# Softmax maxima's parts turned by a transposing DMA instead of TensorE, with SyncE's transfers in a new order

## The chip, the cores and the metric

The kernel runs on one core of a Trainium2 chip. The metric is the device time of one execution in microseconds, lower is better. A timing is the median of several runs. One execution is also taken by the hardware profiler, and all rows below come from that one.

Engines are named as in the profile: PE (TensorE) with PEld for its weight loads, ACT (ScalarE), DVE (VectorE), POOL (GpSimd) and SP (SyncE), which here only issues DMAs.

## What is computed

A block on x of shape (32, 256, 128): a layer norm, then attention with 16 heads of size 8 and a gated feed-forward layer side by side, both added to x.

```python
xn = _layernorm(x, axis=-1)
x = x + attn(xn) + ffn(xn)
# attn: q, k, v = xn @ w + b per head; softmax(q k^T / sqrt(8)) v; heads joined; @ wo.T + bo
# ffn:  mixes of each token with the one before it (mu_r, mu_k);
#       sigmoid(xr @ W_r.T) * (square(relu(xk @ W_k.T)) @ W_v.T)
```

## The kernel before, in words

A batch is 256 tokens, two tiles of 128 (`ST = 2`). Every engine runs `step(t, ...)` for t = -4 to 32; steps 4 to 27 are in a hardware loop of four. A step of PE, ACT and DVE goes through 16 units u = 0 to 15, one for each head. Step t works on several batches at once: `live(d)` says that batch t+d exists, `n(d)` is the count that a semaphore has once batch t+d is done, and `moved(d, m)` the same for m transfers of 16 each.

**Scores.** Queries and keys are split into three bf16 parts (h, m, l for high, middle, low), so that bf16 matmuls give scores of float32 precision. The parts are made by ACT (`qk_h`, L436), DVE (`qk_rest`, L523) and POOL (`qk_m` L368, `qk_l` L370) from projections that PE makes after u = 15 of the step before (`project`, L665 and L673). SP writes them to a DRAM buffer `spill` (L269 to L272 for h and m, L265 for l, five transfers) and reads them back in the layout that the matmuls want, in two halves of eight heads each (`load_ops(half, ...)`, L242, two transfers for each half, 192 KB each). `load_ops` waits in `after` (L194) for all five spills.

**Maxima and exponentials.** PE computes each head's scores twice: once to find the maximum over keys (L717, two units ahead, so units 14 and 15 serve the first two heads of batch t+2, and units 6 to 13 the second half of batch t+1), and once with the maxima subtracted in the matmul itself (L707), whose result ACT exponentiates (L454). DVE reduces the former to `neg_max` (L557). At u = 14 PE first needs the first half's operands of batch t+2 (`ops_in[0]`), at u = 6 the second half's of batch t+1.

**How the maxima get into the matmul.** POOL splits `neg_max` of one half into three bf16 parts, `max_parts` (`split_max`, L332 to L339: 128 tokens by 48 values). They have to lie across partitions, so PE transposes them, one transpose for each of the two token tiles (L639, at u = 1 for the second half of batch t and at u = 9 for the first half of batch t+1), into a corner of a PSUM bank `misc`. ACT copies them out into `shift` (L424). SP then copies `shift` into three rows of the operands for each of two row groups (`load_shift`, L257, two transfers of 6 KB). PE waits for these (`shift_in`) at u = 0 for the first half and at u = 8 for the second.

**SP's order in a step of before**: wait for x_bo and xn, load x of batch t+4; operands of the second half for t+1 (once exp unit 15 of t-1 has run); high parts of t+2; shift of the second half; middle parts; low parts; operands of the first half for t+2; shift of the first half for t+1; output of t-1 (once POOL has made y). SP's program is in order: an instruction that waits holds back all behind it.

The order of POOL in a step around the change: x_bo (L351), xn (L356), act_sq (L366), qk_m, qk_l, rest (L376), split_max(0), the token mix (L388 to L395), rstd (L402), y (L407), split_max(1).

Of the kernel before, what the change touches and what calls it, by code (L numbers as in the profile page):

```python
# [6 lines left out]
BF16 = mybir.dt.bfloat16  # L7
# [64 lines left out]
def split_attention_ffn_kernel(nc, x, weights, columns, bo, out):  # L72
# [4 lines left out]
    with ExitStack() as ctx:  # L77
# [14 lines left out]
        ident16 = sb("ident16", [P, P], BF16)  # L92
# [21 lines left out]
        max_parts = [sb(f"max_parts{i}", [P, ST, 2, 3, PR], BF16) for i in range(2)]  # L114
        shift = [sb(f"shift{i}", [2 * 3 * PR, S], BF16) for i in range(2)]
# [30 lines left out]
        def shift_in_bank(bank):  # L146
            return bank[0:2 * 3 * PR, 0:S // 2].bitcast(BF16)

# [22 lines left out]
        shift_psum = [sem(f"shift_psum{i}") for i in range(2)]  # L171
# [53 lines left out]
        def _(sp):  # L225
# [26 lines left out]
            def load_shift(half, p, count, before):  # L252

                after(sp, shift_done[half], count)
                after(sp, shift_in[half], before)
                for r in range(2):
                    sp.dma_start(ops[p][RG * r + KS:RG * r + KE, half, 0],  # L257
                                 shift[half][3 * PR * r:3 * PR * (r + 1), :]).then_inc(shift_in[half], 16)
# [14 lines left out]

            def step(t, c, n, moved, paired, quad, live):
# [36 lines left out]

            steps(sp, step, (2, SPILLS))
# [4 lines left out]
        def _(pool):  # L317
# [7 lines left out]
            def split_max(half, count, before):  # L325

                m, zero = neg_max[half], zeros[:, :, :, :]
                part = [max_parts[half][:, :, :, j, :] for j in range(3)]
                last_unit = HALF * (half + 1) - 1
                after(pool, max_done[last_unit], count)  # L330
                after(pool, shift_psum[half], before)
                nc.gpsimd.tensor_tensor(part[0], m[:, :, :, :], zero, ALU.add).then_inc(max_h[half], 1)  # L332
                pool.wait_ge(max_h[half], count)
                nc.gpsimd.tensor_tensor(max_rest[half][:, :, :, :], m[:, :, :, :], part[0],
                                        ALU.subtract).then_inc(max_rest1[half], 1)
                pool.wait_ge(max_rest1[half], count)
                nc.gpsimd.tensor_tensor(part[1], max_rest[half][:, :, :, :], zero, ALU.add).then_inc(max_m[half], 1)
                pool.wait_ge(max_m[half], count)
                nc.gpsimd.tensor_tensor(part[2], max_rest[half][:, :, :, :], part[1],  # L339
                                        ALU.subtract).then_inc(max_split[half], 1)  # L340

            def step(t, c, n, moved, paired, quad, live):
# [24 lines left out]
                if live(2) and live(1):  # L367
# [3 lines left out]
                                            ALU.subtract).then_inc(l_done, 1)  # L371
                if live(-1):
# [6 lines left out]
                if live(1):  # L379
                    split_max(0, n(1), n(0))  # L380
# [28 lines left out]
                if live(1):  # L409
                    split_max(1, n(1), n(0))  # L410

            steps(pool, step, (SPILLS,))

        @block.scalar
        def _(act):
# [4 lines left out]

            def move_shift(half, bank, count, before):
                act.wait_ge(shift_psum[half], count)
                after(act, shift_in[half], before)
                nc.scalar.copy(shift[half][:, :], shift_in_bank(bank)).then_inc(shift_done[half], 1)  # L424
# [14 lines left out]
            def step(t, c, n, moved, paired, quad, live):  # L439
# [8 lines left out]
                for u in range(H):  # L448
# [7 lines left out]
                    if u == 1 and live(0):  # L456
                        move_shift(1, near, n(0), moved(-1, 2))
# [20 lines left out]
                    if u == 9 and live(1):  # L478
                        move_shift(0, far, n(1), moved(0, 2))
# [16 lines left out]
            steps(act, step, (2, SPILLS))  # L496

        @block.vector
        def _(dve):
            for i in range(TURN):  # L500
                nc.vector.memset(xn_t[i][:, 0:1], 0.0)
            nc.vector.memset(zeros[:, :, :, :], 0.0)
            nc.vector.memset(eps[:, :], EPS)
# [5 lines left out]
            def fill_constants():  # L509
                nc.vector.tensor_scalar(w[:, W_VV, :], w[:, W_VV, :], 0.5, None, ALU.mult)  # L510
                nc.vector.tensor_copy(ident16[:, :], ident[:, :]).then_inc(consts_made, 1)
# [98 lines left out]
        def _(pe):  # L610
# [26 lines left out]
            def transpose_shift(half, bank):  # L637
                for st in range(ST):
                    last = nc.tensor.transpose(shift_in_bank(bank)[:, st * P:(st + 1) * P],  # L639
                                               max_parts[half][:, st].rearrange("p r j k -> p (r j k)"),  # L640
                                               ident16[:, :])
                last.then_inc(shift_psum[half], 1)

# [6 lines left out]
            def project(c, n, live):  # L650
# [8 lines left out]
                elif live(1):  # L659
                    pe.wait_ge(shift_done[0], n(1))  # L660
                elif live(2):
# [13 lines left out]
            def step(t, c, n, moved, paired, quad, live):  # L675
                p = c % 2
                near, far = misc[p], misc[1 - p]
                for u in range(H):
# [102 lines left out]
                    if u == 9 and live(1):  # L781
                        pe.wait_ge(max_split[0], n(1))
                        after(pe, att_t_done, n(-1))
                        after(pe, qk_rest_done[0], n(2))
                        if not live(0):
                            pe.wait_ge(consts_made, 2)
                        transpose_shift(0, far)
                    if u == 11 and live(1) and live(0):
                        pe.wait_ge(shift_done[0], n(1))
# [56 lines left out]
```

## Time and profile before

| | us |
|---|---|
| median of 3 runs | 469.37 |
| lowest and highest run | 468.3, 470.76 |
| profiled execution, device time | 468.32 |
| its span in the profile | 466.2 |
| PE busy | 449.2 |
| DVE busy | 400.7 |
| ACT busy | 394.1 |
| POOL busy | 366.5 |

Times in the rows are microseconds from the start of the span unless marked ns. In the timelines a row is a start, a duration, the engine, the line, the instruction, what it writes from what, and how many were merged. Instructions of an engine overlap in part, since they are pipelined. SP's rows are DMA issues: the time that the issue takes on SP, not the transfer; the time to landing stands in the DMA views.

### The profile page before, as it was taken

Reading aid. Unit: us, or ns where it says so; the run is one execution under the profiler, and the core shown is the slowest. Engines: PE = TensorE matmul, PEld = TensorE weight load, DVE = VectorE, ACT = ScalarE, POOL = GpSimd, SP = SyncE. Lnnn points to the kernel's source line nnn. Section 1 sums busy time; section 2 is a strip of 40 time slices with the busy share of each in tenths; the row PEclk is TensorE's granted clock in tenths of the full one; section 3 lists DMA queues with packets and bytes.
Section 4 is the critical chain, followed back from the end, with each engine's and each line's share of the span. In section 5 each row is a group of like instructions: output and inputs, shape, how many; then the busy total and the mean of one; then the engine's idle time right before and its main releaser. Section 6 shows DMA issues by size and latency. Waiting matters only on the chain.

```text
span 466.2 us, 15769 instructions
## 1 busy us (share of the span) xinstructions
PE 449.2 (96%) x5254; PEld 275.1 (59%) x5254; DVE 400.7 (86%) x824; ACT 394.1 (85%) x896; POOL 366.5 (79%) x674
## 2 busy tenths in 40 slices
PE   6689999999999999999999999999999999999996
PEld 5245666666656666556665666566656666666554
DVE  7578999999988999899999999899998999989831
ACT  2138899999988999989998999989998999989894
POOL 6667888888888988888888888888888888887321
PEclk9558999999999999999999999999999999999999
DMA  4533465545345545344554544355545444455100
GB/s 135 158 116 99 124 162 148 142 134 150 109 140 148 157 127 155 108 132 130 148 159 129 156 139 127 104 147 155 159 137 138 136 126 125 137 151 147 51 15 24
DMA packets 86061, 60.43 MB, mean 130 GB/s; under 512 B 6224, under 2 KB 73808, under 8 KB 86032
## 3 DMA queue, kind: packets, MB, share of 16 engines
q1 hardware_dynamic: 86032, 60.06, 45.0%
q8 instruction: 17, 0.28, 0.3%
q14 instruction: 12, 0.10, 0.1%
HBM read 29.89 MB, written 29.36 MB: 127 GB/s over the span
## 4 chain that ended last, share of the span: by engine, by line
PE 88%; DMA 3%; issue 2%; DVE 2%; ACT 2%; SPq 1%; ACTq 0%; DVEq 0%; POOL 0%
PE bank_val L631 26%; PE bank_exp L707 18%; PE bank_max L717 11%; PE misc L736 5%; PE misc L758 4%; PE misc L646 4%; PE misc L665 3%; PE misc L747 3%; PE misc L799 3%; PE misc L792 3%; PE misc L673 2%; PE misc L773 2%; PE misc L768 1%; DMA ops<-spill 1%; DVE neg_max L557 1%
## 5 line engine op out<-in xcount | busy, mean ns | idle before, releaser
L557 DVE TENSOR_REDUCE neg_max<-bank_max 128x2 f32<-128x512 f32 x512 | 327.9, 684 | 37.9 <-PE bank_max L717 32.8
L454 ACT ACTIVATE probs<-bank_exp 128x512 f32<-128x512 f32 x504 | 273.5, 597 | 27.4 <-PE bank_exp L707 25.3
L717 PE MATMUL bank_max<-ops 48*128 48x256 bf16 x1024 | 161.5, 278 | 0.0
L707 PE MATMUL bank_exp<-ops 51*128 51x256 bf16 x1008 | 156.0, 273 | 4.2 <-issue 2.1
L631 PE MATMUL bank_val<-probs,val 128*25 128x256 f32 x2048 | 136.8, 385 | 0.8 <-ACT probs L454 0.8
L707 PEld LDWEIGHTS bank_exp<-ops 51*128 51x128 bf16 x1008 | 74.7, 95 | 66.2 <-issue 51.5
L631 PEld LDWEIGHTS bank_val<-probs,val 128*25 128x25 f32 x2048 | 50.5, 103 | 52.2 <-issue 27.0
L717 PEld LDWEIGHTS bank_max<-ops 48*128 48x128 bf16 x1024 | 77.0, 96 | 5.7
L356 POOL TENSOR_SCALAR xn<-x_in,moments,rstd 128x128 f32<-128x128 f32 x62 | 49.3, 802 | 0.0
L395 POOL TENSOR_TENSOR mixed_x<-mixed_x,xn_t 128x512 f32<-128x512 f32 x32 | 40.7, 1273 | 2.5
L370 POOL TENSOR_TENSOR qk_l<-qk_rest,qk_m 128x512 bf16<-128x512 f32 x31 | 36.0, 1163 | 2.5
L523 DVE SCALAR_TENSOR_TENSOR qk_rest<-misc,col,qk_h 128x256 f32<-128x256 f32 x64 | 30.6, 479 | 6.2 <-ACT qk_h L436 6.2
L391 POOL TENSOR_TENSOR mixed_x<-dx,col 128x512 f32<-128x512 f32 x32 | 33.4, 1042 | 2.5
L436 ACT ACTIVATE qk_h<-misc,col 128x256 bf16<-128x256 f32 x64 | 27.2, 480 | 8.9 <-PE misc L665 7.0
L407 POOL TENSOR_TENSOR y<-projected,rest 128x256 f32<-128x256 f32 x31 | 22.6, 729 | 14.2 <-ACT projected L491 14.2
L366 POOL TENSOR_TENSOR act_sq<-act_r 128x256 f32<-128x256 f32 x32 | 19.6, 613 | 17.0 <-DVE qk_rest L523 17.0
L424 ACT COPY shift<-misc 24x256 bf16<-24x256 bf16 x64 | 23.2, 362 | 9.1 <-PE misc L639 2.5
L351 POOL TENSOR_TENSOR x_bo<-x_in,bo_all 128x256 f32<-128x256 f32 x32 | 23.2, 726 | 4.1 <-issue 3.9
L402 POOL TENSOR_TENSOR rstd<-var_eps,minus_half 128x2 f32<-128x2 f32 x32 | 22.8, 712 | 2.5
L646 PE MATMUL misc<-w,xn_t 128*128 128x128 f32 x128 | 23.1, 304 | 1.3 <-DVE qk_rest L523 1.3
L665 PE MATMUL misc<-xn_t,w 128*128 128x256 f32 x64 | 23.4, 449 | 1.0 <-ACT xn_t L472 1.0
L472 ACT COPY xn_t<-misc 128x256 f32<-128x256 f32 x32 | 12.0, 374 | 14.0 <-PE misc L768 13.9
(77 smaller groups left out, 627.9 us busy)
## 6 DMA issues: line engine op xcount, KB each, us to landing
ops<-spill SPq DMA_DIRECT2D x126, 192.0 KB, 3.4
spill<-qk_h SPq DMA_DIRECT2D x64, 192.0 KB, 3.3
spill<-qk_m SPq DMA_DIRECT2D x64, 128.0 KB, 1.9
x_in<-x SPq DMA_DIRECT2D x32, 128.0 KB, 2.2
spill<-qk_l SPq DMA_DIRECT2D x32, 128.0 KB, 1.8
y_out<-y SPq DMA_DIRECT2D x32, 128.0 KB, 1.9
ops<-shift SPq DMA_DIRECT2D x128, 6.0 KB
w<-weights SPq DMA_DIRECT2D x1, 448.0 KB, 3.0
```

What stands on the lines that cost most here:

```text
L356: last = nc.gpsimd.tensor_scalar(xn[:, i, :], x_in[(c + 3) % TURN][:, i, :], moments[:, i, 0:1], rstd[:, i:i + 1], ALU.subtract, ALU.mult)
L370: nc.gpsimd.tensor_tensor(qk_l[:, :, :], qk_rest[:, :, :], qk_m[:, :, :], ALU.subtract).then_inc(l_done, 1)
L391: nc.gpsimd.tensor_tensor(mix[:, :, :], dx[:, :].unsqueeze(1).broadcast_to([P, 2, S]), col[:, C_MUR:C_MUK + 1].unsqueeze(2).broadcast_to([ ...
L395: nc.gpsimd.tensor_tensor(mix[:, :, :], mix[:, :, :], prev.unsqueeze(1).broadcast_to([P, 2, S]), ALU.add).then_inc(mix_tokens_done, 1)
L454: nc.scalar.activation(probs[g % 2][:, u % G, :, :], exp_bank(u, live)[:, :, :], ACT.Exp, scale=SCALE).then_inc(exp_done[u], 1)
L523: nc.vector.scalar_tensor_tensor(out=qk_rest[:, a, :], in0=bank[:, 0:S], scalar=col[:, C_BQ + a:C_BQ + a + 1], in1=qk_h[:, a, :], op0=ALU. ...
L557: nc.vector.tensor_reduce(out=neg_max[hf][:, :, r, pr], in_=bank_max[MAX_BANK[v]][:, :, :], axis=AX_X, op=ALU.max, negate=True).then_inc(m ...
L631: last = nc.tensor.matmul(bank_val[SW * j:SW * j + MW, g // 2, :], weights[:, 0:MW] if fresh else weights[:, VW:VW + MW], probs[g % 2][:, ...
L646: last = nc.tensor.matmul(bank[:, i * D:(i + 1) * D], xn_t[c % TURN][:, 1 + i * P:1 + (i + 1) * P], w[:, W_V, :], start=True, stop=True)
L665: nc.tensor.matmul(far[:, 0:S], w[:, W_K, :], moving, start=True, stop=True).then_inc(qk_psum[1], 1)
L707: exp_mm = nc.tensor.matmul(exp_bank(u, live)[:, i, :], ops[p][rows, hf, 1, pr, i * P:(i + 1) * P], ops[p][rows, hf, 0, pr, :], start=True ...
L717: max_mm = nc.tensor.matmul(bank_max[MAX_BANK[v]][:, i, :], of[rows, max_hf, 0, max_pr, i * P:(i + 1) * P], of[rows, max_hf, 1, max_pr, :] ...
```

## The change

`max_parts` becomes a tile of 128 x 2 x 128 bf16 of which 48 columns of each 128 are used (the rest is cleared once by DVE), and `shift` one of the same size. The two PE transposes, the ACT copy and the semaphore between them (`shift_psum`) go. In their place SP issues one transposing DMA for each half, from SBUF to SBUF, and `load_shift` waits for that. On POOL, split_max(0) moves ahead of rest, and split_max waits for the last transposing transfer instead of PE's. The waits of PE for `max_split` and `shift_done` go with the transposes.

SP's new order in a step: operands of the second half for t+1; transpose of the second half's parts of t; high parts of t+2; shift of the second half; input x of t+4; middle parts and low parts of t+2; output of t-2 (was: of t-1, at the end); transpose of the first half's parts of t+1; operands of the first half for t+2; shift of the first half for t+1.

```diff
+            def transpose_shift(half, count, before):
+                sp.wait_ge(parts_zero, 1)
+                sp.wait_ge(max_split[half], count)
+                after(sp, shift_in[half], before)
+                sp.dma_start_transpose(shift[half][:, :, :], max_parts[half][:, :, :].rearrange("p n c -> p (n c)")).then_inc(
+                    shift_done[half], 16)
...
             def step(t, c, n, moved, paired, quad, live):
                 p = c % 2
-                if live(4) and live(0):
-
-                    sp.wait_ge(x_bo_done, n(0))
-                    sp.wait_ge(xn_done, n(0))
-                    load_x(t + 4, c)
                 if live(1):
 
                     after(sp, exp_scores[H - 1], n(-1))
                     load_ops(1, 1 - p, moved(1, SPILLS), moved(0, 2))
+                if live(0):
+                    transpose_shift(1, n(0), moved(-1, 2))
                 if live(2):
...
                     spill_part(p, "h", qk_h, h_done, n)
                 if live(0):
-                    load_shift(1, p, n(0), moved(-1, 2))
+                    load_shift(1, p, moved(0, 1), moved(-1, 2))
+                if live(4) and live(0):
+
+                    sp.wait_ge(x_bo_done, n(0))
+                    sp.wait_ge(xn_done, n(0))
+                    load_x(t + 4, c)
                 if live(2):
                     spill_part(p, "m", qk_m, (m_done, m_done), n)
                     spill_l(p, n)
-
+                if live(-2):
+                    store_y(t - 2, p, n(-2))
+                if live(1):
+                    transpose_shift(0, n(1), moved(0, 2))
+                if live(2):
                     after(sp, exp_scores[HALF - 1], n(0))
...
                 if live(1):
-                    load_shift(0, 1 - p, n(1), moved(0, 2))
-                if live(-1):
-
-                    sp.wait_ge(y_done, n(-1))
-                    sp.dma_start(out_dram[t - 1], y[1 - p][:, :].rearrange("p (n d) -> p n d", n=ST)).then_inc(
-                        out_done[1 - p], 16)
...
@@ POOL
                     pool.wait_ge(m_done, n(2))
                     nc.gpsimd.tensor_tensor(qk_l[:, :, :], qk_rest[:, :, :], qk_m[:, :, :],
                                             ALU.subtract).then_inc(l_done, 1)
+                if live(1):
+                    split_max(0, n(1), moved(0, 1))
                 if live(-1):
                     pool.wait_ge(ffn_done, n(-1))
...
-                if live(1):
-                    split_max(0, n(1), n(0))
...
@@ ACT
-                    if u == 1 and live(0):
-                        move_shift(1, near, n(0), moved(-1, 2))
...
-                    if u == 9 and live(1):
-                        move_shift(0, far, n(1), moved(0, 2))
...
@@ PE
-                    if u == 1 and live(0):
-                        pe.wait_ge(max_split[1], n(0))
+                    if u == 3 and live(0):
                         pe.wait_ge(act_r_done, n(0))
                         after(pe, qk_rest_done[1], n(2))
-                        transpose_shift(1, near)
-                    if u == 3 and live(0):
-                        pe.wait_ge(shift_done[1], n(0))
...
-                    if u == 9 and live(1):
-                        pe.wait_ge(max_split[0], n(1))
+                    if u == 11 and live(1) and live(0):
                         after(pe, att_t_done, n(-1))
                         after(pe, qk_rest_done[0], n(2))
-                        if not live(0):
-                            pe.wait_ge(consts_made, 2)
-                        transpose_shift(0, far)
-                    if u == 11 and live(1) and live(0):
-                        pe.wait_ge(shift_done[0], n(1))
                         project_values(c + 1, far)
```

## Rows read from the trace of the kernel before

**Rows 1.** The page: span and busy time by engine.
```profile
span 466.2 us, 15769 instructions
PE 449.2 (96%) x5254; PEld 275.1 (59%) x5254; DVE 400.7 (86%) x824; ACT 394.1 (85%) x896; POOL 366.5 (79%) x674
```

**Rows 2.** One batch: window, length; busy PE, PEld, DVE, ACT, POOL; clock, DMA share, GB/s.
```profile
200.00:213.26 13.26, 13.26 (x165) 8.27 (x164) 12.05 (x26) 12.21 (x29) 11.45 (x21) 1.00 0.52 146
```

**Rows 3.** PE's waits: for whom, us in total, times, longest.
```profile
PE bank_exp L712 <- DMA ops<-spill: 3.0, 2, 1.9
```

**Rows 4.** Timeline of PE over one batch: start, duration.
```profile
205.95 0.28 PE L717 MATMUL bank_max<-ops 48*128 48x256 bf16 x1
...
206.29 0.27 PE L707 MATMUL bank_exp<-ops 51*128 51x256 bf16 x1
...
207.55 0.28 PE L707 MATMUL bank_exp<-ops 51*128 51x256 bf16 x1
...
208.09 1.06 PE L631 MATMUL bank_val<-probs,val 128*25 128x256 f32 x16
...
209.18 0.28 PE L707 MATMUL bank_exp<-ops 51*128 51x256 bf16 x1
...
211.35 1.07 PE L631 MATMUL bank_val<-probs,val 128*25 128x256 f32 x16
212.35 0.28 PE L707 MATMUL bank_exp<-ops 51*128 51x256 bf16 x1
...
213.97 0.28 PE L707 MATMUL bank_exp<-ops 51*128 51x256 bf16 x1
...
219.21 0.28 PE L717 MATMUL bank_max<-ops 48*128 48x256 bf16 x1
...
220.81 0.28 PE L707 MATMUL bank_exp<-ops 51*128 51x256 bf16 x1
```

**Rows 5.** Timeline of SP's issues, some of two batches.
```profile
206.88 0.40 SPq L227 DMA_DIRECT2D x_in<-x  x1
207.39 0.87 SPq L242 DMA_DIRECT2D ops<-spill  x2
208.43 0.91 SPq L272 DMA_DIRECT2D spill<-qk_h  x2
...
211.25 0.93 SPq L272 DMA_DIRECT2D spill<-qk_m  x2
212.46 0.36 SPq L265 DMA_DIRECT2D spill<-qk_l  x1
214.33 0.80 SPq L242 DMA_DIRECT2D ops<-spill  x2
...
222.94 1.52 SPq L257 DMA_DIRECT2D ops<-shift  x2
```

**Rows 6.** SP's waits.
```profile
SPq L194 <- DMA spill<-qk_l: 48.5, 32, 2.9
```

**Rows 7.** Landings: the load issued at 201.6; the pair of 214.33; the page's qk_l; all L242.
```profile
DMA to landing us min/median/max: 3.6/3.6/3.6
DMA to landing us min/median/max: 3.0/3.2/3.3
...
spill<-qk_l SPq DMA_DIRECT2D x32, 128.0 KB, 1.8
...
DMA to landing us min/median/max: 2.9/3.4/5.2
```

**Rows 8.** Groups of PE and ACT instructions that the change removes: busy, mean ns, idle before.
```profile
L639 PE MATMUL misc<-ident,max_parts 128*24 128x128 bf16 x128 | 17.8, 221 | 0.0
L424 ACT COPY shift<-misc 24x256 bf16<-24x256 bf16 x64 | 23.2, 362 | 9.1 <-PE misc L639 2.5
```

**Rows 9.** Timeline of POOL: the last of `split_max`, half 1 then half 0.
```profile
207.13 0.22 POOL L339 TENSOR_TENSOR max_parts<-max_rest,max_parts 128x16 bf16<-128x16 f32 x1
...
213.97 0.22 POOL L339 TENSOR_TENSOR max_parts<-max_rest,max_parts 128x16 bf16<-128x16 f32 x1
```

More of the change, by code:

```diff
@@ L113, in split_attention_ffn_kernel @@
         zeros = sb("zeros", [P, ST, 2, PR])
-        max_parts = [sb(f"max_parts{i}", [P, ST, 2, 3, PR], BF16) for i in range(2)]
-        shift = [sb(f"shift{i}", [2 * 3 * PR, S], BF16) for i in range(2)]
+        max_parts = [sb(f"max_parts{i}", [P, ST, P], BF16) for i in range(2)]
+        shift = [sb(f"shift{i}", [P, ST, P], BF16) for i in range(2)]
         probs = [sb(f"probs{i}", [P, G, ST, S]) for i in range(2)]
@@ L170, in split_attention_ffn_kernel @@
         max_split = [sem(f"max_split{i}") for i in range(2)]
-        shift_psum = [sem(f"shift_psum{i}") for i in range(2)]
+        parts_zero = sem("parts_zero")
         shift_done = [sem(f"shift_done{i}") for i in range(2)]
@@ L250, in load_first_ops, with load_shift @@
                         sp.dma_start(ops[p][RG * r:RG * r + KS, 0, :, pairs], src).then_inc(landed, 16)
-            def load_shift(half, p, count, before):
-                after(sp, shift_done[half], count)
+            def transpose_shift(half, count, before):
[4 more added lines that the diff above has]
+                    shift_done[half], 16)
+            def load_shift(half, p, done, before):
+                sp.wait_ge(shift_done[half], done)
                 after(sp, shift_in[half], before)
@@ L257, in load_shift @@
                     sp.dma_start(ops[p][RG * r + KS:RG * r + KE, half, 0],
-                                 shift[half][3 * PR * r:3 * PR * (r + 1), :]).then_inc(shift_in[half], 16)
+                                 shift[half][3 * PR * r:3 * PR * (r + 1), :, :]).then_inc(shift_in[half], 16)
             def spill_l(p, n):
@@ L272, in spill_part, with store_y @@
                     sp.dma_start(dst, src).then_inc(spill_done, 16)
+            def store_y(b, parity, count):
+                sp.wait_ge(y_done, count)
+                sp.dma_start(out_dram[b], y[parity][:, :].rearrange("p (n d) -> p n d", n=ST)).then_inc(
+                    out_done[parity], 16)
             def step(t, c, n, moved, paired, quad, live):
                 p = c % 2
-                if live(4) and live(0):
-                    sp.wait_ge(x_bo_done, n(0))
-                    sp.wait_ge(xn_done, n(0))
-                    load_x(t + 4, c)
                 if live(1):
@@ L304, in step @@
                 if live(1):
-                    load_shift(0, 1 - p, n(1), moved(0, 2))
-                if live(-1):
-                    sp.wait_ge(y_done, n(-1))
-                    sp.dma_start(out_dram[t - 1], y[1 - p][:, :].rearrange("p (n d) -> p n d", n=ST)).then_inc(
-                        out_done[1 - p], 16)
-            steps(sp, step, (2, SPILLS))
+                    load_shift(0, 1 - p, moved(1, 1), moved(0, 2))
+                if live(-1) and not live(0):
+                    store_y(t - 1, 1 - p, n(-1))
+            steps(sp, step, (1, 2, SPILLS))
             for i in range(2):
@@ L327, in split_max @@
                 m, zero = neg_max[half], zeros[:, :, :, :]
-                part = [max_parts[half][:, :, :, j, :] for j in range(3)]
+                parts = max_parts[half][:, :, 0:2 * 3 * PR].rearrange("p n (r j k) -> p n r j k", r=2, j=3)
+                part = [parts[:, :, :, j, :] for j in range(3)]
                 last_unit = HALF * (half + 1) - 1
                 after(pool, max_done[last_unit], count)
-                after(pool, shift_psum[half], before)
+                after(pool, shift_done[half], before)
                 nc.gpsimd.tensor_tensor(part[0], m[:, :, :, :], zero, ALU.add).then_inc(max_h[half], 1)
@@ L409, in step @@
                 if live(1):
-                    split_max(1, n(1), n(0))
-            steps(pool, step, (SPILLS,))
+                    split_max(1, n(1), moved(0, 1))
+            steps(pool, step, (1, SPILLS))
         @block.scalar
@@ L419, in _ @@
             act.wait_ge(weights_in, 16 * N_WEIGHT_DMAS)
[L421 to L424, printed above, removed]
             def move_values(parity, bank, count):
@@ L494, in step @@
                         nc.scalar.activation(act_r[:, :], far[:, S:2 * S], ACT.Relu).then_inc(act_r_done, 1)
-            steps(act, step, (2, SPILLS))
+            steps(act, step, (SPILLS,))
         @block.vector
@@ L502, in _ @@
             nc.vector.memset(zeros[:, :, :, :], 0.0)
+            for i in range(2):
+                last = nc.vector.memset(max_parts[i][:, :, :], 0.0)
+            last.then_inc(parts_zero, 1)
             nc.vector.memset(eps[:, :], EPS)
@@ L635, in mix_values @@
                 last.then_inc(mix_psum[g], 1)
[L637 to L642, printed above, removed]
             def project_values(c, bank):
@@ L658, in project @@
                     after(pe, act_r_done, n(1))
-                elif live(1):
-                    pe.wait_ge(shift_done[0], n(1))
-                elif live(2):
+                elif live(2) and not live(1):
                     pe.wait_ge(val_done, n(2))
@@ L780, in step @@
                         mix_values(1, n(0), n(-1), p)
-                    if u == 9 and live(1):
-                        pe.wait_ge(max_split[0], n(1))
+                    if u == 11 and live(1) and live(0):
                         after(pe, att_t_done, n(-1))
                         after(pe, qk_rest_done[0], n(2))
-                        if not live(0):
-                            pe.wait_ge(consts_made, 2)
-                        transpose_shift(0, far)
-                    if u == 11 and live(1) and live(0):
-                        pe.wait_ge(shift_done[0], n(1))
                         project_values(c + 1, far)
```

4 lines of the change are left out of this document (removed).

## The prediction

> **What bounds the kernel now.** I read the page first: of a span of 466.2 us PE is busy for 449.2 [rows 1]. The window view of one batch in the middle says the same more sharply: in 13.26 us, at the upper level of the granted clock (1.00, 2.4 GHz), PE has no gap at all, while ACT, DVE and POOL stand at 12.21, 12.05 and 11.45 us [rows 2]. The list of what PE waited for is nearly empty: its longest entry is 3.0 us, at the start [rows 3]. So PE sets the pace, and a batch costs what PE's own instructions cost. The timeline of PE puts a batch's start (u = 0, its first L707) at 207.55 us and the next at 220.81, 13.26 us later [rows 4].
>
> The second thing to look at is SP, which the page does not count as busy. Its timeline shows that it issues nearly all the time in parts of the batch, in one fixed order, each issue blocking those behind it [rows 5]. PE hides this as long as every transfer lands before its use. The one with the least to spare is the operands' first half for batch t+2. In its list of waits SP stands longest, but for the output, at L194 for the landing of qk_l, 48.5 us in 32 waits [rows 6]: at once after it SP issues the two L242 loads (214.33). Their second lands 3.3 us after its issue, at 214.73 + 3.3 = 218.0, and PE wants it at u = 14, at 219.21 [rows 4, 7]. Slack 1.2 us. One batch earlier it was issued at 201.6 and took 3.6 (205.2) against a use at 205.95: slack 0.7 us [rows 4, 7]. This chain runs SP, spill, load, PE, and it is my main reason below.
>
> **The change part by part.** *PE loses four transposes per batch (two pairs).* A transpose lasts 221 ns in the groups [rows 8], but they overlap their neighbours, so I read the gap they make. With a pair: L631 starts at 208.09 and the next L707 at 209.18, 1.09 us. Without: L631 at 211.35, L707 at 212.35, 1.00 us [rows 4]. A pair costs 0.09 us, and x128 instructions are 64 pairs: 64 x 0.09 = 5.8 us. The batch becomes 13.26 - 0.18 = 13.08 us if PE stays the bound.
>
> The Trainium skill, "VectorE: DVE Perf Modes", section "The three transpose paths", puts a 128x128 bf16 transpose at 390 ns on TensorE and 1309 ns by DMA, and says to use TensorE where PSUM will do. By its 390 ns the four would cost 1.56 us a batch; the trace's 0.18 us decides, since they run in a pipeline.
>
> *ACT loses two shift copies* (362 ns each, x64, 23.2 us in all [rows 8]), 0.72 us per batch. ACT is beside the path (12.21 of 13.26), so this is worth nothing; it only adds slack. *PE's waits* on max_split and on shift_done go too, and they cost PE nothing before. *POOL* runs split_max(0) ahead of rest, which makes the first half's parts ready 0.7 us earlier (before, their last part started at 213.97 [rows 9]); two waits change their semaphore. *DVE* clears two small tiles once, and loses one copy: nothing, at the start and beside the first load.
>
> *SP gains two transposing transfers per batch and a new order.* No row shows such a transfer. Two numbers are unknown: H, how long one holds SP, and L, from its issue to its landing. Bounds for H: an ordinary single issue is 0.36 to 0.43 us (qk_l, half of an L242 pair); if it costs as much as two of the heavier ones, one for each 128 columns, it is an L257 pair, 1.5 us [rows 5]. I take 1.0, between them, as a transfer that reorders is nearer to the costly L257 than to the cheap ones. Bounds for L: 1.8 us, what qk_l takes [rows 7]; at the far end 4.2, the median operands load of 3.4 with 0.8 more for the reordering, and beyond it the 5.2 us of the slowest L242 [rows 7]. I take 3.0 for the second half's: it is issued some 0.6 us after the second operands load, on the same queue, and these land 3.3 to 3.6 us after issue [rows 7], so one that waits its turn behind them can't land much sooner than 3.0.
>
> Now the new order of SP, counted from e, the end of the last exp matmul of the batch before (206.29 + 0.27 = 206.56 [rows 4]):
> - operands, second half: issued at e + 0.1 (it waits for that matmul), next issue 208.43 - 207.39 = 1.04 later: e + 1.14.
> - transpose of half 1: its parts' last instruction starts at 207.13 and takes 0.22 [rows 9], e + 0.8, so it doesn't wait. Issued at e + 1.14, lands at e + 4.14.
> - high parts behind it: e + 1.14 + H + 1.0 = e + 3.1, hidden in L.
> - shift of half 1 must wait for the landing: e + 4.2; two issues, 1.52 and a small gap: e + 5.75.
> - input: 207.39 - 206.88 = 0.51: e + 6.26. It stood ahead of e before.
> - middle parts 0.93 and a gap of 0.1: e + 7.29. (Before they started at 211.25, e + 4.7, as soon as POOL had them.)
> - low parts issued at e + 7.3; before at 212.46, e + 5.9. Here the chain is 1.4 us late.
> - output 0.5 and transpose of half 0 (1.0) stand between; issue of the next operands at the later of the low parts' landing (214.33 - 212.46 = 1.87, so e + 9.2) and of these issues (7.3 + 0.46 + 0.51 + 1.0 + 0.1 = e + 9.4).
> - the second of them is issued 0.43 later and lands 3.45 after (mean of 3.3 and 3.6): e + 13.3. PE begins u = 14 then, and ends u = 15 0.61 us later (205.95 to 206.56 [rows 4]).
>
> That closes the loop: the next e is 13.9 us after this one, against 13.26 before and 13.08 that PE needs. The period is 9.9 + L + H (L of half 1's transfer, H of half 0's, and H not under 0.8, since the low parts' landing comes last then). PE, which had no gap, stalls at u = 14 for about 0.8 us. 30 batches load operands two ahead: 30 x (13.9 - 13.26) = 19.2 us. The start adds a little: PE already waits 3.0 us for operands there [rows 3], and the transpose of half 0 now stands ahead of that load: +0.9. Sum against the profiled execution's own 468.3 us (span 466.2 and 2.1 around it): 468.3 + 20.1 = 488.4. The median of the runs is 469.4, 1.1 higher, within the spread of 468.3 to 470.8. I forecast 488 us.
>
> The shift itself is less tight: the second of half 1 is issued at e + 5.0 and, with qk_l's 1.8, lands at e + 6.8; PE needs it at u = 8, at 213.97 = e + 7.4 [rows 4]. Half 0's transfer lands at e + 11.3, its second shift at 11.35 + 0.78 + 1.8 = e + 13.9, and its u = 0 is 1.0 after the next e (207.55 - 206.56), e + 14.9. The second half's operands come 0.7 us earlier than before, a gain on a wait that isn't there.
>
> **The rivals.** *Rival 1, the transposing transfer is as quick as a small plain one.* With L about 1.9 and H about 0.4, which counts as 0.8, the sum 9.9 + 2.7 is 12.6 us, under PE's 13.08. PE stays the bound and all 5.8 us come through: 462.5, or 463.6 by the median. It decides up to L + H = 3.2. For it: 64 KB in one transfer is half of qk_l's 128 KB, and DMA engines are busy for only 0.52 of this stretch [rows 2]. Against it: a whole queue of operands stands just ahead of it. The Trainium skill, "Advanced Engine Details and Errata", section "X-Bar Transpose (TRN2)", states that transposing DMAs are as fast as regular ones. By that rule this rival would hold; no row here shows it.
>
> *Rival 2, the two balance.* L + H near 3.3 gives a period of 13.2 us, and PE's gain is eaten by short stalls: 467 to 471.
>
> *Rival 3, the transfer is slow.* With L + H at 5 or more (its landing like the slowest L242's 5.2, which is in one queue with it) the period is 14.9 or more; at L = 3.64 the shift of half 1 also starts to miss u = 8 (7.41 - 1.14 - 0.05 - 0.78 - 1.8). Then 468.3 + 30 x 1.64 = 517 us and up.
>
> *Rival 4, the change doesn't free what it says:* PE's 0.09 us gaps stay since some other wait fills them; with fast transfers this gives 468 to 469, and it counts to rival 2's case.
>
> **How the numbers follow.** Forecast (slower, 476 to 506): 0.55. Rival 1 (faster): 0.30. Rivals 2 and 4 (within 0.5%, about what a measurement of this kernel can tell from no change): 0.08. Rival 3: 0.07. So faster 0.30, same 0.08, slower 0.62. The likeliest case's own range: L + H from 3.6 to 4.5 gives periods of 13.5 to 14.4, that is 476 to 503, with 3 us more for the spread of the runs. The range must reach down to rival 1, at 462, and leaves out rival 3.
>
> **What would show it.** Right: PE idle in each batch before u = 14 (L717 of v = 0), released by the DMA of ops<-spill, about 0.8 us; the period 13.9; qk_l's issue at e + 7.3 with no wait for POOL; SP waiting for the landing of the transpose ahead of L257. The transposes' gap of 0.09 us gone from PE in any case. Wrong: a PE without gaps and a period of 13.08 (L + H was under 3.2), or the wait at u = 8 instead (the shift, not the operands, was late), or a PE stall that goes with POOL or ACT.

## The result, and the profile after

The changed kernel takes 524.4 us (median of 4 runs, 521.2 to 526.5) against 469.4: a ratio of 1.117, with a 95% interval of 1.109 to 1.124. It is 55 us slower. I had forecast 488 with a range of 462 to 506. The direction and, as it turns out, the mechanism were right. The size was not: 19 us forecast, 55 measured, outside the range.

The page of the changed kernel: span, busy time, and the shares of the chain that ended last.

```profile
span 518.9 us, 15514 instructions
PE 450.9 (87%) x5126; PEld 264.2 (51%) x5126; DVE 402.9 (78%) x825; ACT 381.2 (73%) x832; POOL 367.0 (71%) x674
...
PE 51%; DMA 20%; issue 12%; SPq 8%; DVE 6%; ACT 2%; DVEq 0%; POOL 0%; ACTq 0%; POOLq 0%
```

PE is busy for as long as before [rows 1], though it has 128 instructions fewer, and the span is 52.7 us longer: PE now waits. (That it is busy for as long, with less to do, comes in part from two stretches at a lower granted clock, see below.) The chain has DMA (20%) and SP's queue (SPq, 8%) in it, which had 3% and 1% before.

What PE waited for (total, times, longest), and the same for SP and for one line of DVE:

```profile
PE bank_exp L704 <- issue: 41.6, 31, 2.6
PE bank_exp L704 <- DVE neg_max L563: 5.8, 15, 1.3
PE bank_exp L709 <- DMA ops<-spill: 5.4, 2, 3.5
...
SPq L239 <- PE bank_exp L704: 59.5, 30, 2.6
SPq L261 <- DMA shift<-max_parts: 34.1, 33, 2.4
...
DVE stats L583 <- DMA x_in<-x: 13.2, 23, 2.0
```

One wait of about 1.3 us in every batch makes 41.6 of the 52.7 us. "issue" means that the view found no releaser, so I looked up its place in the chain of waits:

```profile
216.02 1.38 issue
217.40 0.27 PE bank_exp L704
...
231.16 1.05 issue
232.21 0.27 PE bank_exp L704
```

Both stand behind the last L637 group of a batch with two more units to go (SP's wait for the last exp matmul ends at 218.05 and 232.86, 0.65 us after each): this is u = 14. What was late there shows in SP's timeline of the same batch, with the landings of its two transposing transfers and of the operands load behind them:

```profile
218.05 0.79 SPq L239 DMA_DIRECT2D ops<-spill  x2
218.94 1.21 SPq L253 DMA_TRANSPOSE shift<-max_parts  x1
220.31 0.98 SPq L276 DMA_DIRECT2D spill<-qk_h  x2
222.30 1.54 SPq L261 DMA_DIRECT2D ops<-shift  x2
224.11 0.40 SPq L224 DMA_DIRECT2D x_in<-x  x1
224.57 0.96 SPq L276 DMA_DIRECT2D spill<-qk_m  x2
225.58 0.50 SPq L269 DMA_DIRECT2D spill<-qk_l  x1
226.26 0.39 SPq L280 DMA_DIRECT2D y_out<-y  x1
226.76 1.21 SPq L253 DMA_TRANSPOSE shift<-max_parts  x1
228.07 0.98 SPq L239 DMA_DIRECT2D ops<-spill  x2
...
232.86 0.32 SPq L239 DMA_DIRECT2D ops<-spill  x1
```

```profile
L253 SPq DMA_TRANSPOSE shift<-max_parts x1: 1205/1205/1205, 218.9 to 218.9; - x1
...
DMA to landing us min/median/max: 3.3/3.3/3.3
...
L253 SPq DMA_TRANSPOSE shift<-max_parts x1: 1207/1207/1207, 226.8 to 226.8; - x1
...
DMA to landing us min/median/max: 2.3/2.3/2.3
...
L239 SPq DMA_DIRECT2D ops<-spill x2: 423/466/508, 228.1 to 228.6; - x2
...
DMA to landing us min/median/max: 3.3/3.4/3.5
```

The load of the first half's operands (ops<-spill at 228.07) is issued 10.0 us after the last exp matmul of the batch before, where it was 7.8 after it in the kernel before (214.33 - 206.56 [rows 5, 4]). The second of the pair lands 3.5 us after 228.6, at 232.1, and PE goes on at 232.21. The batch takes 232.86 - 218.05 = 14.81 us.

Below I give for each run the mean time of a batch in the middle, from eight batches (the issue of x_in, one per batch, from the 17th to the 25th of those in the steps). It is 13.39 us in the kernel before and 14.81 in the changed one. 30 times the difference is 43 us of the 55.

### The profile page after: what moved, and what is told of

Its sections match the earlier page's. It is cut to its first block, busy times and chain, and to the rows that moved or that the text cites. A ratio compares the mean times of both kernels' runs of the same rounds, so it can differ in the third digit from the quotient of the medians.

```text
span 518.9 us, 15514 instructions
## 1 busy us (share of the span) xinstructions
PE 450.9 (87%) x5126; PEld 264.2 (51%) x5126; DVE 402.9 (78%) x825; ACT 381.2 (73%) x832; POOL 367.0 (71%) x674
## 4 chain that ended last, share of the span: by engine, by line
PE 51%; DMA 20%; issue 12%; SPq 8%; DVE 6%; ACT 2%; DVEq 0%; POOL 0%; ACTq 0%; POOLq 0%
PE bank_val L637 15%; PE bank_exp L704 12%; DMA shift<-max_parts 11%; DMA x_in<-x 6%; PE bank_max L714 6%; SPq L261 4%; PE misc L645 4%; DVE neg_max L563 3%; PE misc L786 3%; PE misc L779 3%; SPq L239 3%; PE misc L729 2%; PE misc L751 2%; PE misc L740 2%; PE misc L662 1%
## 5 line engine op out<-in xcount | busy, mean ns | idle before, releaser
L704 PE MATMUL bank_exp<-ops 51*128 51x256 bf16 x1008 | 160.0, 273 | 52.9 <-issue 41.6
L714 PE MATMUL bank_max<-ops 48*128 48x256 bf16 x1024 | 165.7, 279 | 0.0
L637 PE MATMUL bank_val<-probs,val 128*25 128x256 f32 x2048 | 137.5, 386 | 0.8 <-ACT probs L462 0.8
L714 PEld LDWEIGHTS bank_max<-ops 48*128 48x128 bf16 x1024 | 75.0, 96 | 5.3
L637 PEld LDWEIGHTS bank_val<-probs,val 128*25 128x25 f32 x2048 | 50.6, 103 | 52.1 <-issue 27.0
L413 POOL TENSOR_TENSOR var_eps<-moments,eps 128x2 f32<-128x2 f32 x32 | 6.3, 197 | 28.2 <-DVE moments L595 28.2
L583 DVE BATCH_NORM_STATS2 stats<-x_in 128x6 f32<-128x128 f32 x64 | 15.5, 283 | 13.3 <-DMA x_in<-x 13.2
L345 POOL TENSOR_TENSOR max_parts<-neg_max,zeros 128x16 bf16<-128x16 f32 x64 | 14.2, 222 | 14.9 <-DVE neg_max L563 11.9
```

The lines of the kernel that those rows point to most:

```text
L637: last = nc.tensor.matmul(bank_val[SW * j:SW * j + MW, g // 2, :], weights[:, 0:MW] if fresh else weights[:, VW:VW + MW], probs[g % 2][:, ...
L704: exp_mm = nc.tensor.matmul(exp_bank(u, live)[:, i, :], ops[p][rows, hf, 1, pr, i * P:(i + 1) * P], ops[p][rows, hf, 0, pr, :], start=True ...
L714: max_mm = nc.tensor.matmul(bank_max[MAX_BANK[v]][:, i, :], of[rows, max_hf, 0, max_pr, i * P:(i + 1) * P], of[rows, max_hf, 1, max_pr, :] ...
```

## The experiments

All are compared with the kernel before, timed on the same chip (468 to 469 us in each set). Where no interval is given, it is one timing. The changed kernel was not timed again in these sets; its 524.4 us are those above.

**The order alone.** SP's new order in the kernel before, PE's transposes, ACT's copies and POOL's order kept. The diff is an excerpt, against the changed kernel: SP's side of half 1.

```diff
-                if live(0):
-                    transpose_shift(1, n(0), moved(-1, 2))
...
-                    load_shift(1, p, moved(0, 1), moved(-1, 2))
+                    load_shift(1, p, n(0), moved(-1, 2))
```

> The kernel before with PE's transposes kept and only SP's transfers in the new order. My theory (the loop through SP closes late because of the two transposing transfers) expects that without them low parts are issued 6.2 us after the end of the last exp matmul, the next operands land at 12.1, and PE wants them at 12.7: no stall, 469 us (467 to 471). The rival, that the new order itself is what costs (input x issued late, so that DVE waits for it at u = 7, and output and shift ahead of the operands), expects 480 us or more, with a DMA wait of DVE's bn_stats.

469.4 us, ratio 1.0007 (0.9989 to 1.0024), 13.37 us per batch. In its timeline the low parts go out 6.3 us after the operands' issue at 208.32, and the next operands as soon as these have landed:

```profile
214.63 0.49 SPq L265 DMA_DIRECT2D spill<-qk_l  x1
...
216.75 0.79 SPq L242 DMA_DIRECT2D ops<-spill  x2
```

The new order is harmless by itself. It does move the issue of the first half's operands, from 7.8 to 8.4 us after the last exp matmul, but the slack in front of u = 14 takes that.

**No transfers.** The changed kernel with both `sp.dma_start_transpose` left out; shift holds zeros, and `load_shift` waits for POOL's parts.

```diff
-                sp.wait_ge(shift_done[half], done)
+                sp.wait_ge(max_split[half], split)
```

> The changed kernel with both transposing transfers left out (shift holds zeros, so the maxima are not subtracted; load_shift waits for POOL's parts instead). Theory: PE is the bound again and keeps the 5.8 us that its 64 pairs of transposes took: 463.5 us (462 to 466). The rival, that something else in the change costs, leaves it above 475 us; that PE's gaps do not go leaves it at 469.

461.9 us, ratio 0.987 (0.984 to 0.989), 13.18 us per batch. PE waits for a DMA twice, at the start, as before [rows 3]. The page's busy time:

```profile
PE 441.2 (96%) x5126; PEld 262.7 (57%) x5126; DVE 400.6 (87%) x827; ACT 377.3 (82%) x832; POOL 366.2 (80%) x674
```

So a batch is 0.2 us shorter without the four transposes. ACT's copies, the waits between them and POOL's old order went with them and were not tried apart. The whole loss belongs to the two transposing transfers. With the first experiment this splits the change: order 0, transposes and what went with them -6.6, transfers about +62.

**Transfers in the old order**, each directly ahead of its shift (half 1 shown; input and output are back in their old places too).

```diff
                 if live(0):
+                    transpose_shift(1, n(0), moved(-1, 2))
                     load_shift(1, p, moved(0, 1), moved(-1, 2))
```

> The changed kernel with the transposing transfers each directly ahead of its shift, in SP's old order. Theory: each transfer's landing (2.3 to 3.3 us) now stands bare in SP's program and SP becomes the bound with some 16 us per batch: 555 us (535 to 580). If the new order were what costs, this would be 470 to 490 us.

598.2 us, 17.5 us per batch. SP and PE now wait for the same thing:

```profile
SPq L261 <- DMA shift<-max_parts: 137.9, 64, 4.0
...
PE bank_exp L703 <- DMA ops<-shift: 79.8, 55, 3.4
```

The new order saves 74 us of what the transfers cost. I had put this 43 us too low. SP is the bound, as expected, but its steps add up to more than 16 us: from the input issue at 211.81 to the next at 229.00, with no wait for PE, they take 17.2 us, of which 3.3 and 3.5 pass between a transfer and its shift and 2.0 between the low parts and the operands. PE's waits for late shifts (about 1.5 us each) follow from that. PE's granted clock often fell to 0.50 (1.2 GHz) here with such waits, and PE was busy for 490.8 us instead of the 441.2 without transfers. This isn't what the batches cost: between 194 and 229 us the clock was 1.00 throughout, and the two batches there took 17.5 and 17.2 us.

**A plain copy in the transfer's place.** Same tile, same waits; the parts aren't turned.

```diff
-                sp.dma_start_transpose(shift[half][:, :, :], max_parts[half][:, :, :].rearrange("p n c -> p (n c)"))
+                sp.dma_start(shift[half][:, :, :], max_parts[half][:, :, :])
```

> The changed kernel with each transposing transfer replaced by a plain copy of the same 64 KB tile, same place, same waits (the parts are not turned, so the maxima are wrong). If most of the 3.3 us landing is queueing behind the operands, the copy lands after 2.9 us, holds SP for 0.4 instead of 1.2, and the batch takes 14.0 us: 497 us (488 to 508). If the reordering itself is slow, the copy lands after 2 us and the time falls to 470 us. If a transposing transfer is as quick as a plain one, nothing changes: 524 us.

507.3 us, 14.40 us per batch. The landings of half 1's copy, behind the operands, and of half 0's:

```profile
L253 SPq DMA_DIRECT2D shift<-max_parts x1: 547/547/547, 316.0 to 316.0; - x1
...
DMA to landing us min/median/max: 3.5/3.5/3.5
...
L253 SPq DMA_DIRECT2D shift<-max_parts x1: 548/548/548, 323.9 to 323.9; - x1
...
DMA to landing us min/median/max: 1.9/1.9/1.9
```

Two thirds of the loss are there without any transposing. Behind the operands the plain copy lands no sooner (3.5 us) than the transposing one (3.3), and with no operands ahead of it the transposing one lands after 2.3 (below, half 1's transfer first): what makes that landing long is the two loads of operands issued just ahead of it. The transposing transfer costs more in one thing that can be read directly, the time that it holds SP, 1.2 us against 0.55, and in the clear it lands 0.4 us later (2.3 against 1.9). The Trainium skill, "Advanced Engine Details and Errata", section "X-Bar Transpose (TRN2)", says that transposing DMAs are as fast as regular ones. For this tile of 64 KB the landing behind operands agrees, the 0.4 us in the clear and above all the hold of the issuing engine do not.

**One half only.** In each of these one transfer is left out and its shift holds zeros (half 1's is shown).

```diff
-                if live(0):
-                    transpose_shift(1, n(0), moved(-1, 2))
```

> The changed kernel with the transfer of half 1 left out (its shift stays zero, so these eight heads' maxima are not subtracted). Theory: SP's shift no longer waits for a landing behind the operands, some 2.2 us leave the loop and PE is the bound again: 464 us (462 to 470). If both transfers cost alike (contention among the DMA engines), half of the loss goes: 493 us.

> The changed kernel with the transfer of half 0 left out instead (its shift stays zero). Theory: it holds SP for 1.2 us, but 0.9 of these pass while the low parts land, so only some 0.45 us per batch go: 511 us (505 to 516). If both cost alike: 493 us.

Without half 1's transfer: 473.8 us, 13.47 per batch. Without half 0's: 502.9 us, 14.39. So without half 1's transfer 51 us go, without half 0's 22; the sum is more than the 62 us of both, so they are not simply additive. They are far from equal, as the loop has it: half 1's stands in it with its whole landing, and half 0's only with the rest of its hold that the low parts' landing doesn't cover. Both expectations were missed, by 10 and 8 us. For the second, the middle batches came out as expected (0.42 us less, 0.45 forecast); why the total fell by more than 30 times that stays open. For the first, SP's timeline shows what I left out:

```profile
325.77 0.36 SPq L274 DMA_DIRECT2D spill<-qk_l  x1
...
327.07 1.20 SPq L253 DMA_TRANSPOSE shift<-max_parts  x1
328.38 0.99 SPq L239 DMA_DIRECT2D ops<-spill  x2
```

Once the chain is no longer late, half 0's transfer has to wait for POOL's parts (it goes out at 327.07), and still holds back the operands to 328.38, 2.6 us behind the low parts instead of 1.9 [rows 5]. PE's waits at L709 are 9.6 us in total.

**Filling the wait.** Input and output are issued while SP only waits for half 1's landing.

```diff
                     spill_part(p, "h", qk_h, h_done, n)
-                if live(0):
-                    load_shift(1, p, moved(0, 1), moved(-1, 2))
                 if live(4) and live(0):
...
                     load_x(t + 4, c)
+                if live(-2):
+                    store_y(t - 2, p, n(-2))
+                if live(0):
+                    load_shift(1, p, moved(0, 1), moved(-1, 2))
```

> The changed kernel with input x and output y issued in the 1.0 us in which SP only waits for the landing of half 1's transfer, instead of behind the shift and behind the low parts. Theory (the loop is the sum of SP's steps and two landings): low parts come 0.5 us earlier and nothing but half 0's transfer stands between them and the operands, so these go out at the low parts' landing; 1.1 us less per batch, 30 batches: 491 us (483 to 497). If it is not SP's order but the transfers' own time that counts, it stays at 515 or more.

498.0 us, ratio 1.065 (1.058 to 1.071), 13.91 per batch; 0.9 us less than the changed kernel, where I expected 1.1; the total is 1 us above my range. The low parts go out at 312.99, 7.1 us after the first operands issue at 305.85 (7.5 before the edit), and the next operands 2.0 after them:

```profile
305.85 0.79 SPq L239 DMA_DIRECT2D ops<-spill  x2
...
312.99 0.51 SPq L269 DMA_DIRECT2D spill<-qk_l  x1
...
315.01 0.91 SPq L239 DMA_DIRECT2D ops<-spill  x2
```

**The same with half 0's transfer behind the first half's operands** instead of ahead of them.

```diff
-                if live(1):
-                    transpose_shift(0, n(1), moved(0, 2))
...
+                if live(1):
+                    transpose_shift(0, n(1), moved(0, 2))
                 if live(1):
                     load_shift(0, 1 - p, moved(1, 1), moved(0, 2))
```

> The gap-filled kernel with half 0's transfer moved behind the first half's operands. Theory: the operands gain nothing (they go out at the low parts' landing already), but the transfer now queues behind 384 KB and lands after 3.3 us instead of 2.3, the shift of half 0 goes out only then, and the next step's operands are held back by 1.1 us: 525 us (515 to 540). If what counts is the time that the transfer holds SP ahead of the operands, it gets faster than the 498 us of the gap-filled one.

543.7 us, 15.4 per batch: slower, as expected, but 4 us above my range. The transfer, which landed after 2.3 us, now takes 3.7 behind the operands, and PE waits for the shift instead. PE's clock fell several times here too (0.92 in the mean), but batches at 1.00 take as long: 15.0 us between 168.5 and 213.5, 15.1 to 15.7 between 415.9 and 461.8.

```profile
L253 SPq DMA_TRANSPOSE shift<-max_parts x1: 1212/1212/1212, 314.2 to 314.2; - x1
...
DMA to landing us min/median/max: 3.7/3.7/3.7
...
PE bank_exp L704 <- DMA ops<-shift: 39.2, 33, 2.7
```

**Half 1's transfer first**, ahead of the operands; input ahead of it and output last.

```diff
+                if live(0):
+                    transpose_shift(1, n(0), moved(-1, 2))
                 if live(1):
 
                     after(sp, exp_scores[H - 1], n(-1))
                     load_ops(1, 1 - p, moved(1, SPILLS), moved(0, 2))
-                if live(0):
-                    transpose_shift(1, n(0), moved(-1, 2))
```

> The changed kernel with half 1's transfer ahead of the second half's operands, input x ahead of both, and the output last. Theory: with no operands in the queue ahead it lands after 2.3 us instead of 3.3, the shift goes out some 0.3 us earlier than with the gap filled, nothing else in between: period 13.5 us, 484 us (476 to 492), with some PE waits at u = 6 for the operands that now go out later. If its 3.3 us were its own time, it lands as late as before and the time is 500 or more.

486.3 us, ratio 1.037 (1.030 to 1.043), 13.82 per batch: the fastest form of the change with two operand tiles. The transfer lands after 2.3 us; the wait has moved to u = 6, for the second half's operands, whose second load is issued at 318.0 and lands 3.9 us later:

```profile
317.44 0.99 SPq L239 DMA_DIRECT2D ops<-spill  x2
...
DMA to landing us min/median/max: 3.7/3.8/3.9
...
322.00 0.27 PE L704 MATMUL bank_exp<-ops 51*128 51x256 bf16 x1 [0.55 <-issue]
```

**Four operand tiles**, so that no load has to wait for the last exp matmul, and both halves of batch t+2 are loaded together into tile q = (c + 2) % 4, behind half 0's transfer. Beside it the kernel before with the same tiles.

```diff
-        ops = [sb(f"ops{i}", [P, 2, 2, PR, S], BF16) for i in range(2)]
+        ops = [sb(f"ops{i}", [P, 2, 2, PR, S], BF16) for i in range(4)]
...
-                    load_ops(1, 1 - p, moved(1, SPILLS), moved(0, 2))
...
+                    load_ops(1, q, p, moved(2, SPILLS), moved(1, 2))
...
+                for i in (2, 3):
+                    nc.vector.memset(ops[i][:, :, 1, :, :], 1.0).then_inc(k_filled[i], 1)
```

> The changed kernel with four operand tiles instead of two, so that both halves of batch t+2 are loaded together and no load waits for the last exp matmul; half 1's transfer then goes out as soon as POOL has its parts, with no operands ahead of it. Order in a step: x, transfer of half 1, high parts, shift, middle, low, transfer of half 0, operands of both halves, shift, output. Theory (time = the larger of PE's own 13.1 us and the loop through SP): after the last exp matmul transfer at 0.85, shift at 3.2, low parts at 5.9, operands at 7.9, landed at 11.9, wanted at 12.5; no stall, and PE's 5.8 us are kept: 463 us (461 to 466), faster than both kernels. Rival (transposing transfers disturb PE's or the other transfers' speed wherever they stand): over 469.

> The kernel before with the same four operand tiles and both halves loaded together, in its old order otherwise. Theory: PE was the bound and still is, so nothing changes: 469 us (467 to 471). If the earlier load of the second half were worth something by itself, it would be under 467.

491.3 us (ratio 1.047, 1.044 to 1.050) and 474.8 us (1.011, 1.006 to 1.016). Both missed (463 and 469 expected). The kernel before has its 13.37 us per batch as ever; the 5 us are one wait at the start, since DVE fills the new tiles ahead of work that PE needs:

```profile
PE misc L646 <- DVE qk_rest L523: 5.7, 1, 5.7
```

The changed kernel has the same wait (5.3 us), and per batch 13.93 us. PE waits at u = 14 for the operands, which half 0's transfer holds back, and in 17 batches at u = 0 for the shift, behind 768 KB of operands:

```profile
316.90 1.21 SPq L253 DMA_TRANSPOSE shift<-max_parts  x1
318.22 1.93 SPq L239 DMA_DIRECT2D ops<-spill  x4
...
PE bank_exp L704 <- DMA ops<-shift: 6.8, 17, 1.1
```

**Both mended**: the second half's operands behind half 0's shift, the tiles filled by POOL.

```diff
-                    load_ops(1, q, p, moved(2, SPILLS), moved(1, 2))
                 if live(1):
                     load_shift(0, (c + 1) % 4, moved(1, 1), moved(0, 2))
+                if live(2):
+                    load_ops(1, (c + 2) % 4, p, moved(2, SPILLS), moved(1, 2))
```

> The kernel with four operand tiles, mended in two places: the second half's operands go out behind half 0's shift instead of ahead of it (PE waited 0.3 to 0.5 us at u = 0 for that shift, which had 768 KB in the queue ahead), and the two new tiles are filled by POOL in its idle time instead of by DVE (PE waited 5.3 us once at the start for DVE). Theory: the queue is empty ahead of both transposing transfers and both shifts, operands land at 12.2 against 12.5 after the last exp matmul; PE is nearly without gaps: 466 us (462 to 470), at or a little below the kernel before. Rival: the stall at u = 14 stays since half 0's transfer still holds SP when the low parts have landed: 480 us or more.

476.3 us, ratio 1.016 (1.012 to 1.021), 13.44 us per batch. This missed as well (466 expected). In the middle this is level with the kernel before, and still short of the 13.18 without transfers: a part of the stall at u = 14 is left. The rest is lost in the first batches, for example at the second load of operands at 32.91, before which PE waits 3.9 us:

```profile
32.91 0.39 PE L712 MATMUL bank_exp<-ops 48*128 48x256 bf16 x1 [3.88 <-DMA ops<-spill]
...
324.07 0.27 PE L707 MATMUL bank_exp<-ops 51*128 51x256 bf16 x1 [0.17 <-issue]
```

No version with correct maxima beats the kernel before. All that could still be won is the 6.6 us between it and the kernel without transfers.

## Why the prediction was right or wrong

*PE is the bound before, and its transposes are worth 0.09 us a pair.* Right. 5.8 us forecast; without transposes and transfers the kernel is 6.6 us faster.

*The loop through SP closes late, at u = 14.* Right, in place and order: the stall is at u = 14 and ends within 0.1 us of the landing of ops<-spill (232.1 and 232.21), SP waits for the transfer ahead of the shift, and POOL's parts no longer set the low parts' issue. Undoing it step by step (order alone, either half, wait filled, transfer first) moved the time the way the loop says each time, with sizes up to 10 us off.

*The size of the loop.* This is the first step that failed: the sum of SP's steps. I had 13.9 us per batch; the changed kernel has 14.81 in the traced batch. My steps against that batch:

| step | forecast | measured |
|---|---|---|
| operands to half 1's transfer | 1.04 | 0.89 |
| half 1's transfer to its shift (L) | 3.05 | 3.36 |
| shift to input | 1.56 | 1.81 |
| input, middle parts to low parts | 1.54 | 1.47 |
| low parts to output, to half 0's transfer | 0.97 | 1.18 |
| half 0's transfer to operands (H) | 1.1 | 1.31 |
| second operands load, its landing | 3.88 | 4.0 |
| landing to the end of the last exp matmul, and 0.1 | 0.71 | 0.8 |

No step is far off, but six came out longer and only two shorter, and together they add up to 0.96 us. Since everything in the loop counts in full, that is more than the whole growth of a batch that I forecast (0.64). L and H make 0.5 of it: L is 3.3 us where I took 3.0, H is 1.2, inside my bounds, where I took 1.0. Most of the rest are gaps between issues (0.2 to 0.3 us ahead of x_in and ahead of y_out) that I had read off as nothing from a batch where SP wasn't late.

*The first batches.* The second step that failed. 30 times the difference in the middle is 43 us of the 55. I priced all batches by one in the middle. Early in the run some issues take 0.6 to 1 us longer; the kernel before has them as well, mostly hidden. In the changed kernel they stand in the loop. The middle parts' pair below takes 1.60 us where it takes 0.96 later on; from this batch's x_in (84.70) to the next (100.53) it is 15.8 us:

```profile
85.13 1.60 SPq L276 DMA_DIRECT2D spill<-qk_m  x2
```

Four batches from there (84.70 to 148.20) have a mean of 15.87 us against 13.52 before, 4.3 us in all over the 14.81 of the middle. Long issues are not the whole of it. Two of them (qk_m at 85.13, qk_l at 102.01) make 1.6 us, and half 1's transfer took 4.7 and 4.3 us from issue to shift at 126.07 and 142.13, instead of the 3.3 to 3.6 of the middle: another 2.2. Why issues and landings are longer there is open. PE's projections of batch 10 start 18.7 us later than in the kernel before and those of batch 31 50.3 us later, so the first ten batches lose more each than the later ones, and some 2 us come behind the last.

*The clock.* I left out that a waiting PE can lose clock. Towards the end of its longest wait at u = 14 (58.4 to 61.0) the granted clock fell to 0.50 (1.2 GHz), where it stayed from 60.7 to 67.5 us. It was there again from 487.4 to 490.8, behind waits of 1.49 and 0.49 us; an exp matmul then took 0.42 us instead of 0.27. The row below the wait is a window, with the clock (0.69 in the mean) ahead of its last two numbers:

```profile
61.03 0.37 PE L704 MATMUL bank_exp<-ops 51*128 51x256 bf16 x1 [2.60 <-issue]
...
58.00:65.00 7.00, 4.40 (x32) 2.16 (x26) 2.67 (x5) 3.00 (x7) 3.95 (x9) 0.69 0.41 118
```

It is no rival for the size. The two stretches are 10.2 us long together, so PE lost at most some 5 us in them. The four slow batches above ran at 1.00 throughout, as did the eight of the middle. In the batch with the first low stretch PE stood at u = 14 for only 0.24 us (at 77.39): the slower matmuls most likely took up what would have been waiting.

*The input.* I wrote that it stood ahead of the batch before and priced only its issue. I left out its reader: DVE reads it at u = 7 of the same step. It now lands at 211.3 in a batch where PE is through with u = 7 before 210.4. DVE waits for it in 23 batches (13.2 us in total), and PE for DVE's maxima (5.8 us). With input moved up into the wait, this went (PE's waits for the maxima at this line fell to 0.5 us). While the loop is late it costs little, since PE stalls at u = 14 anyway.

*The rivals.* Rival 1 needed L + H under 3.2; it is 4.5. Its rule, a transposing DMA as quick as a plain one, nearly holds for the landing, and the plain copy shows that even then it wouldn't have come out: 507 us. Rival 3's landing of over 5 us didn't occur; its time of 517 was nearer than mine, by another way. My upper end, 4.5 for L + H, was in fact the value measured, and gave only 503, since I took the other steps and the early batches as exact.

## What to carry to other kernels

An off-path resource that goes through a fixed order (here SP) has a slack that can be read as a loop: from one use to the next, every issue, every landing that it waits for, and nothing may be left out once the sum passes the slack. Here the slack was 0.7 to 1.2 us. The change put 2.2 us into the loop (the operands' issue at 10.0 instead of 7.8) to save PE 0.2. By the first experiment some 0.6 of that are the new order, which alone fits the slack, and 1.6 the two transfers. When such a loop closes late, every gap between issues counts in full in each iteration, and so do the slow first passes: widen the estimate on the slow side. And look for who reads a transfer that is moved, not only for what its issue costs.

## What the runs showed of the hardware

- A transposing transfer of 128 x 256 bf16 from SBUF to SBUF holds SP for 1.2 us (median 1.206 of 64 in the changed kernel, the longest 1.9), where a plain copy of the same tile holds it for 0.55 (median of 64) and most other single issues take 0.4 to 0.5.
- In the middle batches it lands 2.3 us after its issue when no operands were issued just ahead, and 3.3 to 3.7 when two 192 KB loads were; a plain copy 1.9 and 3.5. The slowest of the 64 in the changed kernel, early in the run, took 4.7.
- A load of 192 KB, issued in pairs, lands after 3.0 to 5.0 us in the changed kernel (median 3.5 of 126); with four in a row the median is 4.0.
- In a wait of PE of 2.60 us the granted clock fell from 1.00 to 0.50 (1.2 GHz), and rose again 6.8 us later. It fell as well after waits of 1.49 and 0.49 us close together, and not after one of 2.28 us in the same run (ahead of 109.65).
